# A two-stage transformer block on eight cores: loading order and PSUM banks of its prologue changed

### Which function is being tuned?

```python
xn = layernorm(x)                          # x: (8, 4096, 1024) f32, one sequence per core
# branch 1: two layers of
h   = shift_token(y)                       # second half of the features comes from the token before
q, k, v = split(h @ wqkv)                  # 8 heads of 64
q, k = rotary_xpos(l2norm(q) * qs, l2norm(k) * ks)
y   = y + local_attention(q, k, v) @ wo    # windows of 512, each looks at itself and the one before
h   = layernorm(shift_token(y)) * lg + lb
a, g = split(h @ w1 + b1)                  # 2 x 2730
y   = y + (a * gelu(g)) @ w2 + b2
# branch 2: s = layernorm(band(qkv(xn)) @ v), a banded product without softmax
out = x + s * silu(y)
```

### Which lines change?

1. Loads: the first x tiles are waited for before the second and third third of the QKV weights are asked for; ScalarE no longer loads the second block into xr0 and xr1 at the start, but into the four buffers of the first block, each when that block's tile has been read. The output projection's weights (wo) are loaded at slot 12 instead of before the loop.
2. The bf16 copy of layer 0's QKV weights in DRAM is written from SBUF by SyncE's queue, where three casts from DRAM to DRAM on GpSimd's queue made it.
3. Second block: statistics in slots 8 to 11, one reciprocal root for all four tiles in slot 12, normalised tiles in slots 13 to 16 into four buffers, turns in slots 14 to 21 in banks 0 to 3.
4. All later blocks of x are turned in bank 6, q and k stay in bank 7, and the QKV units of all steps rotate over banks 4 and 5.
5. The first two feed-forward pairs of step 0 are computed together, four banks side by side, for each piece of the normalised h (pe_first).

```diff
@@ -141,14 +141,35 @@
 P1SQ_AT = {2: 0, 3: 1, 10: 2, 12: 3}
-P1SUM_AT = {2: 0, 3: 1, 10: 2, 12: 3}
+P1SQ_FIRST = {8: 0, 9: 1, 10: 2, 11: 3}
 P1XN_AT = {6: 0, 9: 1, 14: 2, 17: 3}
+P1XN_FIRST = {13: 0, 14: 1, 15: 2, 16: 3}
+P1RS_AT = {5: (0,), 13: (1,)}
+P1RS_FIRST = {12: (0, 1)}
 P1H_AT = {8: 0, 9: 1, 11: 2, 12: 3, 16: 4, 17: 5, 19: 6, 20: 7}
+P1H_FIRST = {14: 0, 15: 1, 16: 2, 17: 3, 18: 4, 19: 5, 20: 6, 21: 7}
 X_AT = {7: 2, 10: 3}
...
 NC_W = 12
-TR_SLOT = {i: k for k, i in TR_AT.items()}
+def p1sq_at(m):
+    return P1SQ_FIRST if m == 1 else P1SQ_AT
+def p1xn_at(m):
+    return P1XN_FIRST if m == 1 else P1XN_AT
+def p1rs_at(m):
+    return P1RS_FIRST if m == 1 else P1RS_AT
+def p1h_at(m):
+    return P1H_FIRST if m == 1 else P1H_AT
@@ -172,6 +193,8 @@
+LN_SEQ = tuple(range(NKC))
@@ -299,6 +322,19 @@
+    def x_tile(m, j):
+        return x_sb[j] if m == 1 else xr[j % 2]
+    def xn_tile(m, j):
+        return xn_sb[j] if m == 1 else xnb
+    def wait_x(eng, m, j):
+        if m == 1:
+            eng.wait_ge(d_x[j], 32)
+        else:
+            eng.wait_ge(d_xr[j % 2], 16 * ((m - 2) * 2 + j // 2 + 1))
@@ -477,6 +513,9 @@
         sp_tab(sp, 0)
+        for r, w in enumerate((W[0], W[1], Wv0)):
+            sp.wait_ge(d_Wf[r], 16)
+            sp.dma_start(out=dr["wqks"][0, r], in_=flat(w)).then_inc(d_cq, 16)
         for s in range(-1, NSTEP):
@@ -588,6 +627,7 @@
             pl.wait_ge(pe_a, 12)
+            pl.wait_ge(d_cq, 48)
         pl.dma_start(out=flat(w2sl[c % 3]), in_=dr["w2"][0, c]).then_inc(d_f2[c % 3], 16)
@@ -613,13 +653,13 @@
         for r, t in enumerate((W[0], W[1], Wv0)):
+            if r == 1:
+                for i in range(4):
+                    pl.wait_ge(d_x[i], 16)
             pl.dma_start(out=flat(t), in_=dr["wqkv"][0, r]).then_inc(d_Wf[r], 16)
...
         pl.memset(yh[:, :, 0, 0:1], 0.0).then_inc(ini, 1)
-        for i in range(2):
-            pl.wait_ge(d_xr[i], 16)
-        pool_wo(pl, 0)
         pl.wait_ge(d_const, NCONST)
@@ -640,17 +680,29 @@
                 if n == 0 and k == 12:
-                    for i in range(2):
-                        pl.wait_ge(d_xr[i], 32)
+                    for i in range(4):
+                        pl.wait_ge(d_x[i], 32)
+                    pool_wo(pl, 0)
                     for kk in range(4):
                         pool_w1(pl, kk)
-                    for r in range(3):
-                        pl.dma_start(out=dr["wqks"][0, r], in_=dr["wqkv"][0, r]).then_inc(d_cq, 16)
                 if 2 <= n < NW and k in CAST_AT:
+    def pe_first(pe):
+        for k in range(2):
+            pe.wait_ge(d_f1[k], 16)
+        pe.wait_ge(q1_ev, 8)
+        for kc in LN_SEQ:
+            pe.wait_ge(a_h2, LN_SEQ.index(kc) + 1)
+            for b in range(4):
+                mm = pe.matmul(out=PS[:, b, :],
+                               lhsT=w1sl[b // 2][:, kc, (b % 2) * 128:(b % 2) * 128 + 128],
+                               rhs=h2n[:, kc, :], start=(kc == LN_SEQ[0]), stop=(kc == LN_SEQ[-1]))
+                if kc == LN_SEQ[-1]:
+                    mm.then_inc(pe_w1, 1)
@@ -664,7 +716,7 @@
         for ga in range(2):
-            if ga == 1 and s + 2 < NW and k in P1H_AT:
+            if ga == 1 and s + 2 < NW and k in p1h_at(s + 2):
                 pe_p1(pe, s + 2, k)
@@ -689,37 +741,37 @@
             pe.wait_ge(a_h2, n * 8)
-        elif u >= 3:
-            q = u - 3
+        elif u >= 2:
+            q = u - 2
             if q < 8:
...
         for kc in range(NKC):
-            mm = pe.matmul(out=PS[:, 4 + u % 3, :], lhsT=hv(kc, w, tt * 128, 128),
+            mm = pe.matmul(out=PS[:, 4 + u % 2, :], lhsT=hv(kc, w, tt * 128, 128),
                            rhs=src[:, kc, :], start=(kc == 0), stop=(kc == NKC - 1))
+    def p1_bank(m, h):
+        return h % 4 if m == 1 else 6
     def pe_p1(pe, m, k):
-        h = P1H_AT[k]
+        h = p1h_at(m)[k]
         X = (m - 1) * 4 + h // 2
         pe.wait_ge(q1_xn, X + 1)
-        if h:
+        if m > 1 and h:
             pe.wait_ge(q1_ev, (m - 1) * 8 + h)
-        nt = len([q for q in TR_AT if q < k])
-        if nt:
-            pe.wait_ge(v_tr, (m - 1) * 8 + nt)
+        elif m == 1 and h >= 4:
+            pe.wait_ge(q1_ev, h - 3)
         for q in range(4):
             kc = (h % 2) * 4 + q
-            mm = pe.matmul(out=PS[:, 7, q * 128:(q + 1) * 128],
-                           lhsT=xnb[:, kc * 128:(kc + 1) * 128], rhs=ident[:],
+            mm = pe.matmul(out=PS[:, p1_bank(m, h), q * 128:(q + 1) * 128],
+                           lhsT=xn_tile(m, h // 2)[:, kc * 128:(kc + 1) * 128], rhs=ident[:],
                            start=True, stop=True)
...
         I = n * 8 + i
-        if n + 1 < NW:
-            pe.wait_ge(q1_ev, n * 8 + len([q for q in P1H_AT if q <= TR_SLOT[i]]))
         pe.wait_ge(v_qn, I + 1)
@@ -735,6 +787,8 @@
             pe.wait_ge(a_v, n * 4 + 4)
+        if j == 1 and n + 1 < NW:
+            pe.wait_ge(q1_ev, 8 * (n + 1))
         if j >= 2:
@@ -823,9 +877,11 @@
             for k in range(PAIRS):
-                if s >= 0:
+                if s == 0 and k == 0:
+                    pe_first(pe)
+                elif s >= 0 and (s or k > 1):
                     pe_pair(pe, s, k)
-                elif k in P1H_AT:
+                elif s < 0 and k in p1h_at(1):
                     pe_p1(pe, 1, k)
@@ -926,7 +982,7 @@
     def act_unit(act, n, u):
-        S = PS[:, 4 + u % 3, :]
+        S = PS[:, 4 + u % 2, :]
         if u < 8:
@@ -950,30 +1006,36 @@
         X = (m - 1) * 4 + j
-        act.wait_ge(d_xr[X % 2], 16 * (X // 2 + 1))
+        wait_x(act, m, j)
         if j == 0:
...
                 act.wait_ge(q1_xn, X)
-        if j == 2:
+        if j == 2 and m > 1:
             act.wait_ge(v_qn, (m - 1) * 8 + 4)
-        if j == 3:
+        if j == 3 and m > 1:
             act.wait_ge(v_ss, m * 8)
...
             act.wait_ge(q1_sq, X)
-        act.activation(out=junk2[j // 3][:], in_=xr[X % 2][:], func=AF.Square,
+        scratch = junk if m == 1 else junk2[j // 3]
+        act.activation(out=scratch[:], in_=x_tile(m, j)[:], func=AF.Square,
                        accum_out=pst[:, 1, j:j + 1]).then_inc(q1_sq, 1)
...
         X = (m - 1) * 4 + j
+        if m == 1:
+            act.wait_ge(p1_xn, j + 1)
+            act.dma_start(out=x_sb[j][:], in_=dr["x"][(4 + j) * 128:(5 + j) * 128, :]
+                          ).then_inc(d_x[j], 16)
+            return
         if j < 2:
             act.wait_ge(pe_pv, CB[m - 1])
-        if X >= 2:
+        if j >= 2 or m > 2:
             act.wait_ge(q1_xn, X - 1)
-        act.dma_start(out=xr[X % 2][:], in_=dr["x"][(4 * m + j) * 128:(4 * m + j + 1) * 128, :]
-                      ).then_inc(d_xr[X % 2], 16)
+        act.dma_start(out=xr[j % 2][:], in_=dr["x"][(4 * m + j) * 128:(4 * m + j + 1) * 128, :]
+                      ).then_inc(d_xr[j % 2], 16)
@@ -988,9 +1050,11 @@
         act.wait_ge(q1_nb, (m - 1) * 2 + j // 2 + 1)
-        if X:
+        if m == 1:
+            act.wait_ge(p1_tr, j + 1)
+        else:
             act.wait_ge(q1_tr, 2 * X)
-        act.activation(out=xnb[:], in_=xr[X % 2][:], func=AF.Identity,
+        act.activation(out=xn_tile(m, j)[:], in_=x_tile(m, j)[:], func=AF.Identity,
                        scale=pst[:, 4, j:j + 1], bias=pst[:, 5, j:j + 1]).then_inc(q1_xn, 1)
@@ -1021,6 +1085,8 @@
         if j == 0:
+            if n == 0:
+                act.wait_ge(d_cq, 48)
             act.wait_ge(pe_a, n * 12 + 12)
@@ -1061,8 +1127,6 @@
     def act_prog(act):
-        act_x(act, 1, 0)
-        act_x(act, 1, 1)
         act.wait_ge(d_const, NCONST)
@@ -1083,6 +1147,8 @@
                            ).then_inc(p1_xn, 1)
+        for it in range(4):
+            act_x(act, 1, it)
         act.wait_ge(ini, 13)
@@ -1097,14 +1163,14 @@
                         act_rs(act, n, RS_AT[k])
-                        if n + 1 < NW:
-                            act_p1rs(act, n + 1, RS_AT[k])
                     if n + 1 < NW:
-                        if k in P1SQ_AT:
-                            act_p1sq(act, n + 1, P1SQ_AT[k])
-                        if k in P1XN_AT:
-                            act_p1xn(act, n + 1, P1XN_AT[k])
-                        if k in X_AT:
+                        for b in p1rs_at(n + 1).get(k, ()):
+                            act_p1rs(act, n + 1, b)
+                        if k in p1sq_at(n + 1):
+                            act_p1sq(act, n + 1, p1sq_at(n + 1)[k])
+                        if k in p1xn_at(n + 1):
+                            act_p1xn(act, n + 1, p1xn_at(n + 1)[k])
+                        if n and k in X_AT:
                             act_x(act, n + 1, X_AT[k])
@@ -1158,14 +1224,12 @@
     def dve_p1(dve, m, k):
-        if k in P1SUM_AT:
-            j = P1SUM_AT[k]
-            X = (m - 1) * 4 + j
-            dve.wait_ge(d_xr[X % 2], 16 * (X // 2 + 1))
-            dve.reduce_sum(out=pst[:, 0, j:j + 1], in_=xr[X % 2][:], axis=AX.X
```

(18 more changed lines are left out.)

### Where does the old version spend its time?

One profiled execution on the slowest core, in us unless ns is written; L12 is line 12 of the kernel. 1 busy time (PEld: TensorE's weight loads), 2 busy tenths in 40 slices (PEclk: granted clock), 3 DMA queues, 4 the chain that ended last, 5 costly groups with the idle time before them and its releaser, 6 DMA issues.

```text
span 3247.0 us, 47789 instructions; the slowest of 8 cores (3229.9 to 3247.0 us)
## 1 busy us (share of the span) xinstructions
PE 3088.6 (95%) x15626; PEld 1401.2 (43%) x15626; DVE 1518.0 (47%) x2431; ACT 1516.4 (47%) x2163; POOL 427.2 (13%) x553
## 2 busy tenths in 40 slices
PE   3599999999999999999999999999999999999996
PEld 1144444444444444444444444444444444444443
DVE  4444545454545454544454545454545442255657
ACT  3435354544435453535353535353535351345555
POOL 4030202111111202020101010101010100000000
PEclk8579999999999999999999999999999999999997
DMA  5689675747483937443424242424242427122222
GB/s 135 131 179 226 192 181 157 187 145 203 132 203 127 210 124 188 136 137 130 158 102 158 102 158 103 158 102 159 102 158 103 159 92 248 69 85 91 105 74 102
DMA packets 116350, 463.57 MB, mean 143 GB/s; under 512 B 12464, under 2 KB 20784, under 8 KB 108592
## 3 DMA queue, kind: packets, MB, share of 16 engines
q1 hardware_dynamic: 99744, 392.94, 35.5%
q0 software_dynamic: 12336, 52.90, 11.1%
q10 hardware_dynamic: 4032, 14.68, 1.4%
HBM read 470.43 MB, written 72.35 MB: 167 GB/s over the span
## 4 chain that ended last, share of the span: by engine, by line
PE 87%; DMA 5%; DVE 3%; issue 2%; ACT 1%; POOL 1%; DVEq 0%; ACTq 0%; SPq 0%; POOLq 0%
PE ps L674 33%; PE ps L782 19%; PE ps L699 9%; PE ps L878 7%; PE ps L762 5%; PE ps L795 4%; PE ps L743 3%; PE ps L881 3%; DMA w1sl<-w1s 2%; PE ps L899 1%; PE ps L913 1%; DMA w2sl<-w 1%; PE ps L806 1%; PE ps L809 1%; DMA w1sl<-w 1%
## 5 line engine op out<-in xcount | busy, mean ns | idle before, releaser
L674 PE MATMUL ps<-h2n,w1sl 128*128 128x512 bf16 x5504 | 1259.6, 383 | 22.1 <-ACT h2n L1060 12.1
L674 PEld LDWEIGHTS ps<-h2n,w1sl 128*128 128x128 bf16 x5504 | 534.5, 99 | 648.2 <-issue 67.7
L782 PE MATMUL ps<-ffn,w2sl 128*128 128x512 bf16 x2816 | 656.9, 381 | 8.6 <-DMA w2sl<-w 8.6
L1213 DVE SCALAR_TENSOR_TENSOR ffn<-ps,c_cols,gel 128x512 bf16<-128x512 f32 x336 | 252.1, 750 | 691.5 <-PE ps L674 516.6
L1009 ACT ACTIVATE gel<-ps,c_cols 128x512 bf16<-128x512 f32 x336 | 230.6, 686 | 447.6 <-PE ps L674 445.4
L782 PEld LDWEIGHTS ps<-ffn,w2sl 128*128 128x128 bf16 x2816 | 267.7, 98 | 335.0 <-issue 38.5
L1027 ACT ACTIVATE pT<-ps,negm 128x1024 bf16<-128x1024 f32 (+3 forms) x312 | 317.9, 1077 | 26.6 <-PE ps L743 26.0
L602 POOL TENSOR_TENSOR t<-qc,tab 128x512 f32<-128x512 bf16 x128 | 163.0, 1273 | 943.1 <-ACT qc L940 753.4
L878 PE MATMUL ps<-xnT,W 128*128 128x512 bf16 x1024 | 230.8, 379 | 1.2 <-DVE yh L1296 1.2
L937 ACT ACTIVATE sqb<-ps 128x512 bf16<-128x512 f32 x128 | 76.3, 596 | 293.7 <-PE ps L699 293.6
L699 PE MATMUL ps<-W,yl 128*128 128x512 bf16 x752 | 197.7, 386 | 2.1 <-DVE yh L1348 2.1
(11 more groups left out here) (134 smaller groups left out, 2930.3 us busy)
## 6 DMA issues: line engine op xcount, KB each, us to landing
w1sl<-w1s SPq DMA_DIRECT2D x330, 512.0 KB, 4.5
w2sl<-w2s SPq DMA_DIRECT2D x120, 704.0 KB, 4.8
W<-wqks SPq DMA_DIRECT2D x45, 1024.0 KB, 7.8
x<-x SPq DMA_DIRECT2D x32, 512.0 KB, 3.4
out<-x SPq DMA_DIRECT2D x32, 512.0 KB, 2.6
xr<-x ACTq DMA_DIRECT2D x28, 512.0 KB, 5.7
w1sl<-w POOLq DMA_DIRECT2D x22, 512.0 KB, 10.0
w1s<-w1sl SPq DMA_DIRECT2D x22, 512.0 KB, 9.5
```

Source lines behind the costliest of these rows:

```text
L674: mm = pe.matmul(out=PS[:, 2 * (k % 2) + ga, :], lhsT=w1sl[K % 4][:, kc, ga * 128:(ga + 1) * 128], rhs=h2n[:, kc, :], start=(kc == 0), sto ...
L782: mm = pe.matmul(out=PS[:, c % 2, :], lhsT=w2sl[C % 3][:, fk, :], rhs=ffn[:, fk, :], start=(fk == 0), stop=(fk == PAIRS - 1))
L1213: dve.scalar_tensor_tensor(out=ffn[:, k, :], in0=PS[:, 2 * (k % 2) + 1, :], scalar=b1_c(s // NW, 1, k), in1=gel[k % 2][:], op0=ALU.add, op ...
```

### How fast was the old version?

| | us |
|---|---|
| median of 3 runs | 3258.88 (3256.28 to 3516.13) |
| the profiled execution, its own time | 3248.51 |
| its span on the slowest core (core 4) | 3247.0 |
| spans of the 8 cores | 3229.9 to 3247.0 |
| TensorE busy | 3088.6 (95%) |
| VectorE, ScalarE, GpSimd busy | 1518.0, 1516.4, 427.2 |

### Did it help?

New time over old: 0.9898, so faster.

| | before | after |
|---|---|---|
| median of the undisturbed runs, us | 3259 (3256.28, 3258.88, 3261.01) | 3226 (3224.61, 3225.94, 3225.97) |
| ratio after / before, 95% interval | | 0.9898 (0.9876 to 0.9921) |
| profiled execution, its own time | 3248.51 | 3225.94 |
| its span on the slowest core | 3247.0 (core 4) | 3224.4 (core 7) |
| mean span of the 8 cores | 3237.4 | 3212.9 |

Two of the five runs of the changed kernel had one die slowed down and are left out of the ratio. The ratio says 33 us less (26 to 40); the two profiled executions differ by 22.6 us on the slowest core and 24.5 in the mean of the cores, where the profiled execution of the kernel before (3248.51 us) was faster than its three timed runs.

What follows compares the result with a forecast made beforehand. TensorE was taken as busy nearly everywhere except in step -1 and at its end, where a chain through all engines bounds the time. 24 + 4 + 12 - 4 = 36 us, so 3258.9 - 36 = 3223 us, range 3208 to 3240.

Steps and rivals of the forecast that it cites:

- x lands 5 us earlier and all starts 5 us earlier: Kernel start: x lands an estimated 5 us earlier, sharing queues with one weight load instead of three, without xr's 1 MB.
- From the first unit to the first attention 19 us are saved, 24 with the landing: Stretch from 34.4 to 101.2 us: attention would start near 77, 24 us earlier than before, the landing's 5 included.
- the 15 forecast: After the last rotation: VectorE's 16 copies and products of 0.7 us behind ScalarE's four normalisations, some 15 us.
- the row of rotations: Before the first attention: GpSimd's eight rotations, one every 3.4 us, take 27 us, running from about 35 to 62.
- The first two pairs side by side are worth 4 us: Step 0's start: 24 of 32 matmuls, 0.4 us each, stood behind the last piece; most hides, counted as 4 us.
- The separate bank takes away 12 of 14.9 us of waits, and 4 us come back as waits for weights of step 0: Later steps: 12 of 14.9 us waiting for q and k's copy go; 4 us return waiting for step 0's weights.
- The net of 8 us: Later steps: 12 us of copy waits removed, less 4 us given back to waits for step 0's weights.
- Two banks instead of three for the QKV units could cost 0.5 us per unit: All 16 steps: TensorE waits for ScalarE's copy, 0.5 us at 11 units each, 88 us, so 3311; unlikely, slower 0.02.
- 24 + 4: Kernel start: 24 us from the two stretches up to first attention, plus 4 us from the pairs side by side.

### Why the prediction came out right, and where its steps were off

The forecast was 3223 us, 36 us less than before; the change took 33 us off (ratio 0.9898, interval 0.9876 to 0.9921), inside the range of 3208 to 3240. It was right in where the time lay, and in the sign of each step. The sizes of its steps were not all right: the start of the kernel brought less than forecast and the later steps more, by the measured times. That the sum came so near is in part luck.

The main cause of the outcome is twofold, and within the noise the parts add. With the rebuilt prologue alone (the first two pairs side by side and two banks for the QKV units included) the kernel took 0.9940 of the time before (about 20 us less); with the separate PSUM bank for the turns of x in the later steps alone it took 0.9949 (17 us less).

1. **x lands 5 us earlier and all starts 5 us earlier.** This step failed. The last tile of x landed 10.3 us earlier on the slowest core (12.9, was 23.2 us) and 9.2 us earlier in the mean of the cores, but the first QKV unit started only 0.6 us earlier in that mean. There are two reasons. In the kernel before, of the four squares on ScalarE only the fourth waited for x (core 4):

```profile
23.37 1.06 ACT L1073 ACTIVATE p1junk<-p1x 128x1024 bf16<-128x1024 f32 x1 [1.93 <-DMA p1x<-x]
```

That wait was 1.0 to 2.8 us over the eight cores, and more than that an earlier landing alone could not save there. The first square stood behind a constant of 256 KB that VectorE needs first (it started on it at 15.3 us). The change also put the wait for x into GpSimd's queue ahead of nine memsets that the squares wait for: the first square started at 18.5 us instead of 17.8 on the slowest core, at 19.4 instead of 17.9 in the mean. With the memsets put ahead of that wait the first turns came at 24.9 us, 2.2 us earlier than in the changed kernel and 2.8 earlier than before; what VectorE waited for then was the constant, which lands at 15.0 us, issued behind five others.

2. **From the first unit to the first attention 19 us are saved, 24 with the landing.** The mechanism was right, the size was not: 10.1 us (65.6 to 55.5 in the mean of the cores; 9.4 on cores 0 to 3), so 10.7 in all. TensorE's waits in this stretch for a normalised tile of x fell from 10.9 to 2.6 us, and the 9.9 us by which the turns of x waited for the copies of q and k went; what the banks, the buffers and the earlier loads did each was not separated. The copies and products after the last rotation took 17 us (69.3 to 86.6 on the slowest core), near the 15 forecast. Mis-sized was the row of rotations: forecast as eight of 3.4 us from about 35 us, which would end at 62; they started at 36.8 and ended at 69.3. GpSimd's fifth, seventh and eighth in the changed kernel:

```profile
52.02 1.72 POOL L642 TENSOR_TENSOR t<-qc,tab 128x512 f32<-128x512 bf16 x1 [2.73 <-ACT qc L996]
...
59.76 1.47 POOL L642 TENSOR_TENSOR t<-qc,tab 128x512 f32<-128x512 bf16 x1 [1.01 <-DVE qa L1307]
...
66.83 1.16 POOL L642 TENSOR_TENSOR t<-qc,tab 128x512 f32<-128x512 bf16 x1 [4.34 <-DVE qa L1307]
```

The price of 3.4 us came from the first four, where VectorE has little else to do. From the fourth on the starts are 5.2, 4.0, 3.8 and 7.1 us apart. The 5.2 and the 4.0 could have been read before: there the fourth started at 49.64, the fifth and sixth were

```profile
55.29 1.71 POOL L602 TENSOR_TENSOR t<-qc,tab 128x512 f32<-128x512 bf16 x1 [3.24 <-ACT qc L940]
...
59.27 1.48 POOL L602 TENSOR_TENSOR t<-qc,tab 128x512 f32<-128x512 bf16 x1 [1.01 <-DVE qa L1244]
```

The fifth starts late since its copy on ScalarE stands behind the reciprocal roots of slot 5. From slot 8 on, VectorE's adds, which free the rotation's buffers, stand behind the second block's sums (1.21 us each) and the products and copies of q. Moving TensorE's order alone gained 0.5 us there; with the sums cut to a sixteenth as well it was 2.4 us. What of the shortfall is left beyond that was not isolated.

3. **The first two pairs side by side are worth 4 us.** Right: with the pairs put back in turn, step 0's slots took 121.1 us instead of 116.0, and 3.8 us of that were left at the projection that follows.

4. **The separate bank takes away 12 of 14.9 us of waits, and 4 us come back as waits for weights of step 0.** The mechanism was right: with the shared bank put back into the changed kernel, TensorE waited 13.8 us for the copy of q and k between 330 and 1700 us in the mean of the cores (13.9 before the change), and with the separate bank not at all in the turns of x. The net of 8 us was too small by the measured times: 17 us (9 to 24) with the bank alone, and 14 us (0.9940 less 0.9898) as the difference when it was taken out of the changed kernel. In the traces, the time from the projection of step 0 to the end was 8.4 us shorter with the bank alone (cores 0 to 3) and 13.5 us longer without it in the changed kernel (mean of the eight). Both terms were mis-sized. From 130 to 1700 us, 15.1 us of waits for the copy were there to be taken away, not 12. What came back depends on what the bank is added to: with the rebuilt prologue, waits for weights rose from 26.9 to 30.3 us in the mean of the eight, nearly all for the w1 slabs of the later steps (10.3 to 13.2) and not for those of step 0, and on cores 0 to 3 not at all (26.4 and 26.3); with the prologue as before, they rose by 7.8 us on cores 0 to 3 (24.6 to 32.4), 3.0 of them in step 0. A wait of 3.7 us for a w2 slab that is gone between 330 and 1700 us is not the bank's: it is gone with the prologue alone too, where the waits for w2 slabs up to 330 us have risen instead (3.9 to 9.0). On the slowest core alone, w1 waits rose from 7.9 to 21.3 us; read there only, one would say that the bank brought nothing, and the run without the rest of the change shows that it did.

The Trainium skill, in "Perfetto Trace Analysis", section "Optimizing Tensor Performance", says that independent matmul groups should rotate through different PSUM banks, so that the copying out of one overlaps the matmuls of the next. The trace agrees: the 13.9 us of waits by which the turns of x stood behind VectorE's copy of q and k in the same bank are zero with a bank of their own.

5. **Two banks instead of three for the QKV units could cost 0.5 us per unit.** It was called unlikely and did not come: with two banks, TensorE waited 0.3 to 1.4 us in all for ScalarE's copy, over the cores of the changed kernel and of the kernel with the bank alone; units that share a bank stand three slots apart.

So the prologue was forecast 24 + 4 and brought about 20, the later steps were forecast 8 and brought 14 to 17 by the measured times, and the sum of 36 met 33. The traces share it out with less for the prologue: on cores 0 to 3, 12 us were gained up to the projection of step 0 by the prologue alone. So how the 33 us divide is known only roughly.

### What carries over to other kernels?

Before a load is made earlier, look at what its first consumer waits for besides: here x came 9 us earlier and was used 0.6 us earlier, behind memsets and a constant. When work is moved into a stretch, take the price of a chain from the time when its helper engine is as loaded as it will be, not from a quiet part: rotations of 3.4 us became one of 7 where VectorE had sums to do between them. A PSUM bank shared by two streams that alternate can make TensorE wait at their exchanges, though each wait is short: 15 waits of at most 1.5 us made 13.9 us here. A trade of one wait for another has to be read over all cores and timed with that part alone.

### What was not expected of the hardware?

The eight cores run the same program and wait very differently for the same transfers: from 330 to 1700 us, TensorE waited for w1 slabs 7.2 us on core 3 and 21.3 on core 7 of the same execution of the changed kernel, and the cores' spans follow this only in part (3197.8 and 3224.4 us). In the kernel before, the cores of one die also had a granted clock of 0.972 to 0.975 and those of the other 0.980 to 0.982; on the first, the slots of step 0 took 124 to 126 us, on the second 119 to 120.
